# Attention over head pairs: a merged exponential, and work moved between VectorE and ScalarE

## The edit

One activation takes the exponential of both heads' banks, for which the eight banks become one tensor. VectorE takes its share of the low halves one slot later in its program. The repeated copies of q and k (operands that are needed on other partitions too) are made by ScalarE from the bank, where VectorE copied them from SBUF. The copy of the weighted sum moves from VectorE to ScalarE, behind the copy of the denominator.

```diff
-        def copy_den(act, nb):
+        def copy_sums(act, nb):
             w = BLOCKS[nb % len(BLOCKS)][1]
             act.wait_ge(pv_done, NT * (nb + 1))
             if nb >= 1:
                 act.wait_ge(value_ready, nb)
             act.activation(inverse[:, 0:w], DEN[:, 0:w], ACT.Copy).then_inc(den_copied, 1)
-
-        def copy_acc(dve, nb):
-            w = BLOCKS[nb % len(BLOCKS)][1]
-            dve.wait_ge(pv_done, NT * (nb + 1))
             if nb >= 2:
-                dve.wait_ge(out_lo_ready, nb - 1)
-            dve.tensor_copy(value[:, nb % 2, 0:w], ACC[:, 0:w]).then_inc(acc_copied, 1)
+                act.wait_ge(out_lo_ready, nb - 1)
+            act.activation(value[:, nb % 2, 0:w], ACC[:, 0:w], ACT.Copy).then_inc(acc_copied, 1)
...
-                    act.activation(first[0:64, i % 2, 0, g * 512:g * 512 + w], bank[0:64, 0:w], ACT.Copy,
-                                   scale=1 / WSCALE)
-                    ins = act.activation(first[64:P, i % 2, 1, g * 512:g * 512 + w], bank[64:P, 0:w], ACT.Copy,
-                                         scale=1 / WSCALE)
+                    for hd, (a, b) in enumerate(((0, 64), (64, 0))):
+                        again = q1[b:b + 64, i % 2, hd, cols] if m == 0 else k2[a:a + 64, i % 2, hd, cols]
+                        act.activation(first[a:a + 64, i % 2, hd, cols], bank[a:a + 64, 0:w], ACT.Copy,
+                                       scale=1 / WSCALE)
+                        ins = act.activation(again, bank[a:a + 64, 0:w], ACT.Copy, scale=1 / WSCALE)
...
-                for hd in range(2):
-                    ins = act.activation(work[0:r, n % RING, hd, 0:w], s.ps[2 * (n % 2) + hd][0:r, 0:w], ACT.Exp,
-                                         scale=scale)
-                ins.then_inc(exp_ready, 1)
+                act.activation(work[0:r, n % RING, :, 0:w], s.banks[0:r, 2 * (n % 2):2 * (n % 2) + 2, 0:w], ACT.Exp,
+                               scale=scale).then_inc(exp_ready, 1)
                 if k == 2 and n > NT:
-                    copy_den(act, n // NT - 1)
+                    copy_sums(act, n // NT - 1)
...
-                        again = q1[b:b + 64, i % 2, hd, cols] if m == 0 else k2[a:a + 64, i % 2, hd, cols]
-                        dve.scalar_tensor_tensor(out=lo, in0=bank[a:a + 64, 0:w], scalar=1 / WSCALE, in1=hi,
-                                                 op0=ALU.mult, op1=ALU.subtract)
-                        ins = dve.tensor_copy(again, hi)
+                        ins = dve.scalar_tensor_tensor(out=lo, in0=bank[a:a + 64, 0:w], scalar=1 / WSCALE, in1=hi,
+                                                       op0=ALU.mult, op1=ALU.subtract)
...
-                if k == 2 and n > NT:
-                    copy_acc(dve, n // NT - 1)
-                if not pools(n):
-                    split_weights(dve, n)
+                if n >= 1 and not pools(n - 1):
+                    split_weights(dve, n - 1)
                 if k == 3 and n > NT:
                     finish_value(dve, n // NT - 1)
...
-            copy_acc(dve, blocks_done - 1)
+            if not pools(PAIRS * SLOTS - 1):
+                split_weights(dve, PAIRS * SLOTS - 1)
...
-    s.ps = [scope.enter_context(nc.psum_tensor(f"bank{i}", [P, 512], F32)) for i in range(8)]
+    s.banks = scope.enter_context(nc.psum_tensor("bank", [P, 8, 512], F32))
+    s.ps = [s.banks[:, i, :] for i in range(8)]
```

More of the change, by code:

```diff
@@ L1590, in job @@
                     w = WIDTH[g]
-                    act.activation(first[0:64, i % 2, 0, g * 512:g * 512 + w], bank[0:64, 0:w], ACT.Copy,
-                                   scale=1 / WSCALE)
-                    ins = act.activation(first[64:P, i % 2, 1, g * 512:g * 512 + w], bank[64:P, 0:w], ACT.Copy,
-                                         scale=1 / WSCALE)
+                    cols = slice(g * 512, g * 512 + w)
+                    for hd, (a, b) in enumerate(((0, 64), (64, 0))):
[3 more added lines that the diff above has]
+                        ins = act.activation(again, bank[a:a + 64, 0:w], ACT.Copy, scale=1 / WSCALE)
                 elif kind == "v":
@@ L1636, in _ @@
                         split(i + 2, SPLIT_SLOTS[n % SLOTS])
-            copy_den(act, blocks_done - 1)
+            copy_sums(act, blocks_done - 1)
             finish_hi(act, blocks_done - 1)
```

## The computation

```python
N, H, HD = 1250, 12, 64
qkv = (x @ Wqkv).reshape(B, T, 3, H, HD)
q, k, v = (qkv[:, :, 0], qkv[:, :, 1], qkv[:, :, 2])
scores = jnp.einsum('bqhd,bkhd->bhqk', q, k) * jnp.float32(HD) ** (-0.5)
attn = jax.nn.softmax(scores, axis=-1)
out = jnp.einsum('bhqk,bkhd->bqhd', attn, v).reshape(B, T, D)
return out @ Wproj
```

## Baseline

| what | value |
|---|---|
| time, median of 3 | 2400.96 us |
| span of the profiled execution | 2401.3 us |
| PE busy in the whole span | 1864.9 us (78%) |
| DVE / ACT / POOL busy in the whole span | 61% / 41% / 24% |
| attention with jobs, 1740 to 1820 us: PE / DVE / ACT busy | 71.24 / 58.06 / 50.89 of 80 us |
| attention with jobs, 1820 to 1900 us: PE / DVE / ACT busy | 74.80 / 59.61 / 49.10 of 80 us |
| last pair, 1900 to 1960 us: PE / DVE / ACT busy | 58.47 / 33.69 / 57.15 of 60 us |
| granted clock in these three stretches | 0.98, 0.98, 1.00 |

### Profiler output for the unedited kernel

The page is one execution under the profiler, slowest core; times in us unless marked ns, Lnnn a source line. Parts: engine busy times, 40 slices in busy tenths (PEclk is TensorE's granted clock), DMA queues, the critical chain, the costliest instruction groups (busy, mean ns, idle before and its releaser), DMA issues. The chain is left out here.

```text
span 2401.3 us, 31742 instructions
## 1 busy us (share of the span) xinstructions
PE 1864.9 (78%) x11858; PEld 1011.9 (42%) x11859; DVE 1472.4 (61%) x2665; ACT 983.2 (41%) x1648; POOL 581.4 (24%) x479
## 2 busy tenths in 40 slices
PE   5758995289888959985946798998989979228993
PEld 2324442144444426653523354544445435115561
DVE  8995646667777743136654667767686744626423
ACT  0003214455555531024414166666666770515431
POOL 6960000222222210002301032324232430630003
PEclk9988995599889879976967699999999999659996
DMA  6002100000000033202110000000000010257535
GB/s 247 1 27 71 44 1 0 20 15 28 26 24 24 26 126 110 67 1 78 40 32 20 19 15 8 14 7 21 1 8 1 1 34 7 72 194 271 202 113 219
DMA packets 75095, 134.27 MB, mean 56 GB/s; under 512 B 10582, under 2 KB 42838, under 8 KB 74944
## 3 DMA queue, kind: packets, MB, share of 16 engines
q1 hardware_dynamic: 68960, 105.84, 12.9%
q0 software_dynamic: 5984, 26.39, 3.3%
HBM read 85.37 MB, written 46.83 MB: 55 GB/s over the span
## 5 line engine op out<-in xcount | busy, mean ns | idle before, releaser
L1505 POOL TENSOR_TENSOR a_p_lo<-a_work,a_p_hi 128x832 f16<-128x832 f32 (+3 forms) x110 | 196.5, 1790 | 476.4 <-ACT a_p_hi L1629 476.4
L979 POOL TENSOR_TENSOR x<-g_work,g_p_hi 128x832 f16<-128x832 f32 (+1 forms) x60 | 110.1, 1836 | 578.6 <-ACT g_p_hi L974 578.6
L1675 DVE TENSOR_REDUCE a_maxima<-bank 128x1 f32<-128x418 f32 x360 | 198.2, 587 | 31.6 <-PE bank L1760 27.5
L1620 ACT ACTIVATE a_work<-bank 128x416 f32<-128x416 f32 (+2 forms) x360 | 166.3, 515 | 54.1 <-PE bank L1782 53.1
L1629 ACT ACTIVATE a_p_hi<-a_work 128x832 f16<-128x832 f32 (+2 forms) x180 | 161.9, 899 | 5.2
L74 PE MATMUL bank<-g_p_hi,h_hi 128*128 128x416 f16 (+1 forms) x480 | 162.9, 339 | 0.0
L75 PE MATMUL bank<-x,h_hi 128*128 128x416 f16 (+1 forms) x480 | 162.9, 339 | 0.0
L76 PE MATMUL bank<-g_p_hi,h_lo 128*128 128x416 f16 (+1 forms) x480 | 162.9, 339 | 0.0
L1760 PE MATMUL bank<-a_k,a_q 128*128 128x418 f16 x360 | 121.2, 366 | 46.5 <-DVE a_maxima L1675 30.4
L381 POOL TENSOR_SCALAR e_one_src<-e_iota,e_table 125x128 f16<-125x128 f16 x192 | 136.6, 729 | 18.4 <-DVE e_table L445 18.4
L570 PE MATMUL bank<-e_one_key,e_one_src 125*128 125x240 f16 x640 | 102.4, 272 | 37.7 <-DVE e_one_src L469 29.3
(11 more groups left out here) (334 smaller groups left out, 4870.2 us busy)
## 6 DMA issues: line engine op xcount, KB each, us to landing
x_w<-in_L_ffn_W SPq DMA_DIRECT2D x48, 384.0 KB, 4.3
slot_rows<-e_zeros SPq DMA_DIRECT2D x1, 10368.0 KB, 37.0
x_row<-slot_rows SPq DMA_DIRECT2D x27, 384.0 KB, 3.4
slot_out<-x_y SPq DMA_DIRECT2D x27, 384.0 KB, 2.6
x<-in_x SPq DMA_DIRECT2D x2, 3456.0 KB
qkv_w<-in_L_ffn_Wqkv SPq DMA_DIRECT2D x18, 384.0 KB, 3.5
w<-in_L_gnn_W SPq DMA_DIRECT2D x4, 1536.0 KB, 6.7
w<-in_L_gnn_W SPq DMA_DIRECT2D x16, 384.0 KB, 5.5
```

Source lines behind the costliest of these rows:

```text
L979: pool.tensor_tensor(self.lo[:, u % 2, k:k + 2, 0:w], work, self.hi[:, u % 2, k:k + 2, 0:w], ALU.subtract).then_inc(self.lo_ready, 1)
L1505: eng.tensor_tensor(p_lo[0:r, n % RING, :, 0:w], work[0:r, n % RING, :, 0:w], p_hi[0:r, n % RING, :, 0:w], ALU.subtract).then_inc(lo_ready ...
L1620: ins = act.activation(work[0:r, n % RING, hd, 0:w], s.ps[2 * (n % 2) + hd][0:r, 0:w], ACT.Exp, scale=scale)
L1675: ins = dve.tensor_reduce(maxima[0:rows(t), hd * NT + t, g:g + 1], bank[0:rows(t), 0:BLOCKS[g][1]], AX.X, ALU.max)
```

## Timing with the edit

The kernel now needs 1.8% more time.

| | before | after |
|---|---|---|
| time, median | 2401.0 us (2400.48 to 2405.96) | 2442.51 us (2438.88 to 2447.67) |
| ratio, 95% interval | | 1.0175 [1.0157, 1.0193] |
| profiled execution: span | 2401.3 us | 2438.2 us |
| DVE / ACT / POOL busy, whole span | 1472.4 / 983.2 / 581.4 us | 1471.0 / 1010.8 / 581.5 us |
| mean length of slot 14 in five pairs | 2.30 us | 6.91 us |

The kernel became 41.5 us slower, where 9 us faster was forecast. The profiled execution after took 2440.27 us by its own time. A slot's length is the distance between the starts of ScalarE's float16 copies of that slot and the next. VectorE ran 90 instructions fewer (2575 after 2665), copies that had kept it busy for 27.4 us in the stage, and is as busy as before; that is the first thing to explain.

The account below looks back on a forecast made before the run. TensorE was taken to bound the attention stage, with holes made by VectorE's in-order program. Some 12 us of the 5.9 + 17 us gain, less 3 us of costs, made 9 us faster: 2392 us, range 2380 to 2400 us.

Parts of the forecast that it names:

- What bounds the stage: Attention stage: TensorE bounds it, idle mostly on banks VectorE has not freed; 27.6 us of waits for row maxima.
- it no longer stands waiting for the weights' high half: VectorE in the pairs: 38.3 us of waits go, 21.3 us in the last pair, about 17 us left for five.
- The copies, 5.9 us: VectorE at blocks' ends: dropping the sum's 0.586 us copy before each reciprocal gains at most 10 x 0.59 = 5.9 us.
- The merged exponential: ScalarE, each slot: one activation for two already overlapping ones brings little, 0 to 0.03 us a slot.
- The costs, 3 us: ScalarE's sum copies in the last pair, 1.5 us; added copies delaying each pair's first maximum, five times, 1.5 us.
- The way to the other side: Projection slots: ScalarE's extra copies delay exponentials and scores' banks, 30 x 0.4 us less 6 us, 2407 us; slower: 0.09.

## Afterwards

### Why the prediction was wrong

The kernel went from 2401.0 to 2442.5 us because VectorE's subtraction of the weights' low half, put one slot later in its program, came to run at the same time as GpSimd's subtraction of the next slot. The same 832 columns take VectorE 1.02 us alone and up to 2.5 us beside GpSimd. Stretched ahead of other long work, it kept VectorE from the row maxima whose banks TensorE needs for up to 7.5 us where it had been 3.55 us. With that one part undone the kernel took 2403.8 us (ratio 1.0003 [0.9992, 1.0013]); with that part alone on the old kernel 2451.7 us (1.0209 [1.0186, 1.0232]); with GpSimd's subtractions cut to 32 of 832 columns, the late slot (2387.3 us) and the old slot (2388.1 us) cost the same.

Point by point:

- **What bounds the stage.** The forecast had TensorE as the bound and the holes in it set by when VectorE frees the banks of the maxima. That was right, and through it the loss passes: over the pairs' slots TensorE's idle time went from 44.3 to 69.8 us.
- **The step that failed: "it no longer stands waiting for the weights' high half", 17 us in five pairs, of which with the copies some 12 us would reach TensorE's holes.** The wait was taken as time to be won while all durations stayed as measured before. But the wait was also what kept the two engines in turn: VectorE began once its slot was ready, and was through before GpSimd had anything to do. Of 70 subtractions on VectorE 5 overlapped one of GpSimd's before, by less than 0.1 us at its end, and none was stretched (1.03 us); after it was 40, with a mean of 1.68 us. The wait did go, from 20.0 us in the five pairs to none, but it was filled by a longer instruction: the group went from 71.7 us for all 70 to 96.8 us for 69. Even with GpSimd's subtractions cut to 32 columns, where the later slot took 33.5 us of VectorE's waits, it won 0.8 us, which is within the noise, and not 12: TensorE's own waits stayed at 34.6 us against 34.9 us. That wait of VectorE had not stood in front of TensorE.
- **Where it hit.** In two slots of each pair the stretched subtraction stands ahead of other long work: 2.51 + 2.75 + 2.06 us of subtraction, reciprocal and multiply, and 2.22 + 2.14 us of subtraction and output's low half. With the subtraction put back in just these slots the kernel took 2407.2 us. TensorE's stalls there, 4.3 and 3.3 us, are followed by matmuls of 0.55 us in place of 0.34 us; behind the first the granted clock was 0.50 for 3 us of work, where the kernel before had 1.00. The pairs' slots took 40.3 us longer, and that is 25.5 us more of idle time and 14.5 us more of busy time for the same matmuls. The forecast had no term for the second part. No run changed the clock alone.
- **The copies, 5.9 us.** This term came to nothing as well. With the late slot undone and the sum's copy and the repeated copies off VectorE, TensorE waited 28.3 us for maxima, against 27.6 us. The copy of the sum had stood among maxima, not in the long stretch of 3.55 us (reciprocal and multiply) between two of them. With the late slot the other parts did matter: the kernel with the late slot alone, which keeps all copies on VectorE and the two exponentials, was 9 us slower than the full change, and there TensorE waited 14.8 us for the last repeated copy of k, where it is 5.0 us in the full change. Which part made the 9 us was not measured.
- **The merged exponential, 0 to 0.03 us a slot.** Two overlapping activations took 0.91 to 0.93 us, the merged one 0.85 to 0.87 us: 0.06 us a slot, twice the upper end of the forecast, and none of it showed in the time: ScalarE waits for TensorE's scores (99.9 us after, 53.1 us before), and with the late slot undone the kernel was level with the one before.
- **The costs, 3 us.** The first maximum of a pair waits 5.0 us in five times where it was 2.5 us (forecast: 1.5 us more). The second copy of a block's sums holds up TensorE 2.6 us in seven times, but before the change the same matmuls stood 2.6 us in fourteen times, so that nothing is lost by it over the pairs. The last pair, where the forecast put 1.5 us, took 53.7 us in place of 53.1 us. With the late slot undone the three other parts together come out at zero: 585.5 us for the pairs' slots against 585.3 us.
- **The way to the other side.** The forecast named ScalarE's extra copies as the strongest way to a slower kernel, with 2407 us. ScalarE's copies had no part in the loss: with them and without the late slot the time was unchanged, and without them and with the late slot the loss was there. A collision between VectorE and GpSimd was in no sentence of the forecast, although the trace of before had it: the low half of the projection weights, 128x768, had a mean of 1484 ns, and in the timeline 2.56 us while GpSimd worked beside it, against 0.95 us alone.

The Trainium skill, page "SBUF — State Buffer", section "SBUF: two separate sides", says that VectorE and GpSimd share a pair of SBUF ports as an exclusive lock, and that a VectorE instruction with two SBUF inputs contends for it with a GpSimd instruction that reads SBUF; whichever starts first keeps it for its whole instruction. The traces agree: GpSimd started 0.14 us ahead, ran its usual 1.76 us, and VectorE ended 0.88 us after it, near the 1.02 us that the subtraction takes alone. In the changed kernel 31 of the subtractions began while one of GpSimd's was under way, and each ended 0.88 to 0.96 us after it. The same page of the Trainium skill, section "Who interferes with whom", adds that an instruction with at most one SBUF input, outside its two-port modes, does not contend; here the 96 reductions of a bank that overlapped GpSimd in the changed kernel took 0.59 us like the other 264, and the reciprocal 2.75 us in every trace. A float16 copy with one SBUF input was stretched, from 0.22 to 1.42 us; no run here shows whether it ran in such a mode.

### What to carry to other kernels

A wait of an off-path engine can be the thing that keeps two engines from stretching each other's instructions. Before removing it, look in the timeline at what the other engine does at the moment to which the work will move, and price the moved instruction with the durations that it, or one like it, shows beside that engine. A group whose mean is well above its shortest instruction (here 1484 ns against 0.95 us) can be the sign that such collisions are there; look at the long ones in the timeline. And idle time in front of a group is worth nothing by itself: ask at which moments the bounding engine waits for a resource (here the two banks), and what stands in the other engine's program just there.

### What the runs showed of the hardware that was not expected

- VectorE's tensor-tensor of 128x832 with both inputs in SBUF: 1.02 us alone, up to 2.52 us beside GpSimd's (2.57 us in the kernel with the later slot alone). A copy of 64x256 float16 within SBUF: 0.22 us alone, 1.42 us beside it, in the kernel with the later slot alone.
- It works both ways: GpSimd's subtraction, usually 1.76 to 1.78 us, took 2.04 us in the kernel before when VectorE's low half of the projection weights was under way until 0.4 us after its start. In the changed kernel it took 2.21 us six times, when a subtraction of VectorE had begun 0.45 us ahead; that one took its usual 1.03 us.
- After a stall of 4.3 us TensorE's granted clock was 0.50 for the next 3 us, with matmuls of 128x416 at 0.55 us in place of 0.34 us.
- With GpSimd's subtractions cut from 832 to 32 columns the kernel with the subtraction in its own slot was 0.5% faster than the kernel before (0.9948 [0.9931, 0.9965]), where uncut it was level with it (1.0003): there too collisions may cost something. The cut also makes GpSimd's low halves ready sooner, so that not all of the 0.5% has to be the collisions'.
